# The last layer's copy of turned tiles: from ScalarE's queue to VectorE's, behind the sum with the second bias

**Profiler page.** One profiled execution on the slowest core, in us unless ns is written; L12 is line 12 of the kernel. 1 busy time (PEld: TensorE's weight loads), 2 busy tenths in 40 slices (PEclk: granted clock), 3 DMA queues, 4 the chain that ended last, 5 costly groups with the idle time before them and its releaser, 6 DMA issues.

```text
span 1220.4 us, 26744 instructions
## 1 busy us (share of the span) xinstructions
PE 955.8 (78%) x6619; PEld 850.0 (70%) x6619; DVE 686.1 (56%) x2834; ACT 670.9 (55%) x2081; POOL 640.6 (52%) x665
## 2 busy tenths in 40 slices
PE   3999999989989998766659889677888786767810
PEld 2899887778989987545458789676777675656610
DVE  3777887735212446777776522156767532556655
ACT  1555555546545557566665445366777554655612
POOL 2323258766774263573113777454301676677675
PEclk9999999979989999688988899898999998988965
DMA  4665345157867673221125677565433675777722
GB/s 107 242 218 197 86 132 147 46 179 227 236 206 213 190 214 106 60 59 46 53 61 147 198 225 228 143 197 139 134 107 93 192 223 172 202 194 214 217 80 63
DMA packets 216242, 189.03 MB, mean 155 GB/s; under 512 B 32288, under 2 KB 184864, under 8 KB 215968
## 3 DMA queue, kind: packets, MB, share of 16 engines
q1 hardware_dynamic: 199712, 153.75, 43.3%
q0 software_dynamic: 16384, 33.59, 9.4%
HBM read 130.82 MB, written 56.43 MB: 153 GB/s over the span
## 4 chain that ended last, share of the span: by engine, by line
PE 61%; issue 15%; DVE 9%; ACT 5%; POOL 5%; DMA 2%; ACTq 0%; SPq 0%; DVEq 0%; POOLq 0%
PE bank L962 21%; PE bank L954 17%; PE bank L944 3%; PE bank L393 3%; POOL l_y L1564 3%; PE bank L446 2%; PE bank L1334 2%; PE bank L414 1%; DVE a_hid L503 1%; POOL a_powers L377 1%; ACT c_e L1402 1%; PE bank L202 1%; PE bank L1351 1%; PE bank L1326 1%; PE bank L211 1%
## 5 line engine op out<-in xcount | busy, mean ns | idle before, releaser
L954 PE MATMUL bank<-e_xT,e_W 128*128 128x128 f32 x1944 | 290.7, 287 | 13.3 <-issue 10.4
L954 PEld LDWEIGHTS bank<-e_xT,e_W 128*128 128x128 f32 x1944 | 260.9, 203 | 17.7 <-issue 12.7
L1019 ACT ACTIVATE e_hidT<-bank,b_b 128x128 f32<-128x128 f32 x596 | 169.9, 368 | 143.7 <-PE bank L954 129.5
L962 PE MATMUL bank<-b_W,e_hidT 128*128 x1192 | 175.6, 292 | 16.4 <-issue 14.2
L962 PE MATMUL bank<-d_W,e_hidT 128*128 x752 | 135.7, 306 | 49.5 <-issue 32.2
L962 PEld LDWEIGHTS bank<-b_W,e_hidT 128*128 128x128 f32 x1192 | 149.8, 197 | 27.6 <-issue 20.0
L962 PEld LDWEIGHTS bank<-d_W,e_hidT 128*128 128x128 f32 x752 | 104.5, 200 | 75.7 <-issue 74.9
L1040 DVE TENSOR_TENSOR e_y<-bank,b_b 128x128 f32<-128x128 f32 x149 | 43.3, 290 | 201.1 <-PE bank L962 199.3
L1019 ACT ACTIVATE e_hidT<-bank,d_b 128x128 f32<-128x128 f32 x376 | 117.1, 364 | 70.4 <-PE bank L954 47.8
L1059 POOL DMA_INDIRECT x_rows<-kept,d_slot x128 | 125.3, 979 | 53.6 <-issue 38.4
L1564 POOL DMA_INDIRECT l_y<-y_rows,d_slot x128 | 125.8, 983 | 37.3 <-issue 34.8
(11 more groups left out here) (175 smaller groups left out, 1836.0 us busy)
## 6 DMA issues: line engine op xcount, KB each, us to landing
e_W<-in_L_ffn_W SPq DMA_DIRECT2D x149, 256.0 KB
e_W<-in_L_ffn_w SPq DMA_DIRECT2D x188, 128.0 KB
e_x<-x_rows SPq DMA_DIRECT2D x165, 128.0 KB
y_rows<-e_y SPq DMA_DIRECT2D x165, 128.0 KB
x_rows<-kept SPq DMA_DIRECT2D x22, 512.0 KB, 4.6
a_adj<-in_adj SPq DMA_DIRECT2D x32, 256.0 KB, 2.9
c_adj<-in_adj SPq DMA_DIRECT2D x32, 256.0 KB, 2.8
xs<-in_x SPq DMA_DIRECT2D x32, 128.0 KB
```

What stands on the lines that cost most here:

```text
L954: mm = pe.matmul(self.hidT_ps[n % 2][:, P * k:P * k + P], self.W1[:, w, P * k:P * k + P], self.xT[:, n % 2], start=True, stop=True)
L962: mm = pe.matmul(self.tile_ps[n % 2][:, 256:256 + D], self.hidT[:, n % 2, P * k:P * k + P], layer.W2[:, bass.ds(e * (layer.K * D) + k * D, ...
L1019: op = act.activation(self.hidT[:, n % 2, P * k:P * k + P], self.hidT_ps[n % 2][:, P * k:P * k + P], ACT.Gelu if layer.gelu else ACT.Relu, ...
```

**Starting point.**

- median of three runs: 1224.2 us (1220.61 to 1226.51)
- the profiled execution: time, span: 1222.14 us, 1220.4 us
- TensorE matmul busy: 955.8 us (78%)
- VectorE busy: 686.1 us (56%)
- ScalarE busy: 670.9 us (55%)
- GpSimd busy: 640.6 us (52%)
- copies L1003 on VectorE (first mixture): 149, 255.7 to 765.0 us
- copies L1003 on ScalarE (last layer): 188, 774.3 to 1160.9 us

**Computes.**

```python
def _L1_ffn_ref(x, gate_w, gate_b, w1, b1, w2, b2, gamma, beta):
    ...
    topk_vals, topk_idx = jax.lax.top_k(gate_logits, K)
    topk_w = jax.nn.softmax(topk_vals, axis=-1)
    h = jax.nn.relu(jnp.einsum('bsh,ehf->bsef', x, w1) + b1)
    expert_out = jnp.einsum('bsef,efh->bseh', h, w2) + b2
    sel = jnp.take_along_axis(expert_out, topk_idx[:, :, :, None], axis=2)
    moe = jnp.sum(topk_w[..., None] * sel, axis=2)
    y = x + moe
    ...
```

**Change tried.** In the last layer (`layer.gelu` is false) the copy of the transposed tile leaves ScalarE's program, where it stood behind the ReLU of tile m, and enters VectorE's, behind the sum of tile m - 1. The first mixture had it there already.

```diff
     def scalar(self, act, chunk, clock):
...
                 op.then_inc(self.hidT_done, 1)
-            if m + 2 < NT and not layer.gelu:
-                self.copy_xT(act, act.copy, base + m + 2)
 
     def vector(self, dve, chunk, clock):
...
                 dve.tensor_tensor(self.y[:, self.row(n)], self.tile_ps[n % 2][:, 256:256 + D],
                                   layer.b2[:, bass.ds(e * D, D)], ALU.add).then_inc(self.y_done, 1)
-            if m + 2 < NT and layer.gelu:
+            if m + 2 < NT:
                 self.copy_xT(dve, dve.tensor_copy, base + m + 2)
```

**Effect.** The kernel now needs 1.6% more time.

| | before | after |
|---|---|---|
| median | 1224.07 us (1220.61 to 1226.51, 4 runs) | 1244.51 us (1238.53 to 1248.14, 4 runs) |
| ratio | | 1.0164, 95% interval 1.0117 to 1.0212 |
| span of the profiled execution | 1220.4 us | 1241.7 us |

The kernel became slower by 1.6%, about 20 us. The first part of the page shows what moved: against the table of before, VectorE is busy for 37 us more and ScalarE for 41 us less, while TensorE's work hardly changes.

What follows compares the result with a forecast made beforehand. The prediction took the last layer's tiles to set the end, through when each copy frees the projection's bank. Terms 10 (tiles) - 4 (ScalarE's waits) + 6 (last norm) gave 12 us more: 1236 us, range 1222 to 1253.

Steps and rivals of the forecast that it cites:

- That the sum of moved busy time is not the matter: Last layer: 188 copies of 0.27 us, 50 us in sum, move to VectorE; neither engine is full, so copy ends count.
- How late the copy would end: Undisturbed last-layer tile: behind VectorE's sum the copy would end near 988.10 us instead of 987.94, 0.16 us later.
- What of that reaches the tile: Three last chunks, 133 tiles: each tile should lose some 0.05 to 0.1 us, 7 to 13 us in all.
- The last norm on VectorE, 3 to 8 us: Last two chunks: norm work and waits for gathered rows delay sums and the copies behind them, 3 to 8 us more.
- ScalarE's relief under attention, 4 us given back: TensorE's 12.0 us of waits for ScalarE's copies, mostly under attention, partly return: 4 us less.
- The sum: Whole kernel: 10 - 4 + 6 = 12 us more, 1236 us.
- The tile term: Three last chunks: later copies cost 7 to 13 us over 133 tiles, entered as 10 us.
- The way to the other side: TensorE's register work fills the 0.16 us gap, hiding the later copy; 12.0 us of waits vanish: 1212 us, chance 0.10.

**Why the prediction was right in direction and range, and where it missed.**

The main cause of the rise from 1224.07 to 1244.51 us, shown: TensorE writes a tile's projection into the PSUM bank from which a later transposed tile is being copied, and must wait for that copy. Behind VectorE's sum with the second bias the copy ended 0.17 us later (median of the second of the four chunks), and the tile that nothing else disturbs grew from 1.42 to 1.59 us. With the copy on ScalarE but made to wait for the same sum, the kernel took 1266.14 us against the 1225.61 of the kernel before beside it; with it on VectorE but ahead of the sum, 1230.24; with transpose and projection in separate banks in the last two chunks, the changed kernel came back to 1229.99. The kernel before gained by separate banks too, to 1214.89, as it had a shorter wait of the same kind.

The Trainium skill, page "PSUM — Partial Sum Buffer", section "PSUM bank collisions raise a hardware error", says why the kernel has that wait: accesses of two engines are to be kept apart by bank and quadrant, not by address. Copy and projection touch columns 0 to 127 and 256 to 383 of one bank. No run here shows a collision; what the runs show is the wait's price.

- **That the sum of moved busy time is not the matter.** Right: 37 us more on VectorE and 41 less on ScalarE, both under 60% busy, told nothing of the 20 us.
- **How late the copy would end.** Forecast 0.16 us, from an instruction that started 0.21 us after a sum. Right: in the median it started 0.21 us after the sum instead of 0.06, took 0.28 instead of 0.27 us, and ended 0.17 us later.
- **What of that reaches the tile.** This is the term that was mis-sized. I took a hand-over of 0.1 to 0.15 us from the copy's end to the projection, read where ScalarE follows TensorE, and so granted the old kernel a slack: 0.05 to 0.1 us per tile, 7 to 13 us in all. (With a copy ending at 988.10 and today's start at 988.18, these hand-overs give 0.02 to 0.07 us, so even the forecast term was rounded up.) From the copy's end to TensorE it was 0.24 us before, in the very tile that I read, and 0.25 us after. There was no slack; the idle 0.16 us that the profile called "issue" was this wait, as separate banks showed by closing it: with ScalarE's copy, the median idle time ahead of the projection in those chunks fell to nothing. The lateness passed on whole, and the three last chunks lost 10.4 + 4.9 + 4.8 = 20 us, some 2 us of it beside a lower clock in the first of the three.
- **The last norm on VectorE, 3 to 8 us.** It was to delay sums, and with them the copies. It did not show. The two chunks beside it lost 9.7 us on 78 tiles, 0.12 us a tile, less than an undisturbed tile loses; and VectorE's waits for gathered rows, 6.6 us before, were gone while the tiles ran. A part is not excluded: TensorE's waits for the ReLU in these chunks rose from 0.7 to 11.5 us, though some of those of before may have stood under "issue".
- **ScalarE's relief under attention, 4 us given back.** Of the 12.0 us that TensorE was shown waiting for ScalarE's copies, most was to lie under attention and partly to return. It failed in reading and in sign: only 4.9 of the 12.0 us lay there, and the chunk under attention took 4.3 us longer. TensorE's idle time ahead of the projection in that chunk rose from 14.7 to 20.4 us, and the waits for the copy in it from 4.9 to 11.2 us: the same wait as in the other chunks.
- **The sum.** 12 us were forecast and 20 measured. The tile term was half of what it should have been, and the two terms beside it, 6 us more for the norm and 4 us less for ScalarE's relief, were both not found but nearly cancel. So the direction came from the right mechanism; that the total came as near as it did, and lay in the range, was partly luck.
- **The way to the other side,** that register work on TensorE fills the 0.16 us gap and hides the later copy: with separate banks the projection follows the matmuls ahead without a gap, so there is no such work in it.

What VectorE itself costs, apart from the place in its queue, is 0.53%, seen with the copy ahead of the sum. With separate banks in the last two chunks these still took 5.2 us more with VectorE's copy than with ScalarE's, at a lower granted clock; why the clock differed is not known.

**What to carry to other kernels.**

When an instruction moves to another engine, compare when it ends, not how busy the engines are: its place in the new queue counts, and here the order of two instructions on VectorE was worth 14 us. Look for who waits for the bank it reads, even where that one uses other columns; a gap that the profile calls "issue" may be such a wait, if what it waits for ended just before the modelled end of the matmuls ahead (here at 987.94 against 988.02 us). Where a spare bank is to be had, splitting the two uses takes the wait away: in the last two chunks alone it made the kernel before 0.8% faster.

**What the runs showed of the hardware.**

- The hand-over from a copy's end to the matmul that waited for it was 0.24 to 0.25 us, alike from ScalarE and VectorE. From the sum's end on VectorE to ScalarE's copy it was 0.03 us. A hand-over read from one pair of engines does not hold for another.
- Two instructions in a row on VectorE start 0.20 to 0.21 us apart while each is shown with 0.28 or 0.29 us, so the second is late by less than the first one's duration.
